# Moving setup work in the head of a kernel of two Mamba layers and a binary convolution block

## The chip, the cores and the metric

The kernel runs on one core of a Trainium2 chip. The core has five engines that work side by side and meet at semaphores: TensorE (PE in the profile), VectorE (DVE), ScalarE (ACT), GpSimd (POOL) and SyncE (SP), which here only issues DMAs. The metric is the device time of one execution in microseconds (us), lower is better. PE runs at one of two clock levels, 1.2 or 2.4 GHz; the profile gives the granted share of the full clock.

## The reference, cut to what matters

The input x is (4, 128, 32, 32) in float32. The same 131,072 values are read as 128 sequences of 32 tokens with 128 channels, twice, and sent through two Mamba layers with weights of their own; then comes a residual block of two 3x3 convolutions with binary weights.

```
def mamba(x):                                   # x: 128 sequences, 32 tokens, 128 channels
    xc, z = split(x @ W_in.T)                   # 256 channels each
    xc = silu(causal_conv4(xc, conv_w) + conv_b)
    dbc = xc @ W_x.T                            # 8 dt ranks, 16 B, 16 C
    dt = softplus(dbc[:8] @ W_dt.T + b_dt)
    A = -exp(A_log)                             # 256 x 16
    for t in tokens: h = exp(dt*A)*h + (dt*xc)*B;  y = sum_n h*C
    return ((y + xc*D_skip) * silu(z)) @ W_out.T

x = mamba1(x) + mamba2(x) + x
out = conv3x3(relu(batch_norm(x)),   mean|w0| * sign(w0))
out = conv3x3(relu(batch_norm(out)), mean|w1| * sign(w1)) + x
```

## The kernel before, in words

The tokens are cut into 8 chunks of 512. An item is one chunk in one of the two Mambas; there are 16 items, and the even ones belong to the first Mamba. Each item has 16 states, and for each state DVE makes one scan over 128 x 1024 elements. All engines follow an order that is written out by hand: each has its own program, a loop `for k in range(-1, ITEMS)` over items and in it `for s in range(NST)` over 16 slots, and tables at the top say in which slot an engine does what, for this item or ahead for the next (`prepare(k + 1, s)`). The pass k = -1 prepares item 0 and is the head's second part. An engine runs its own instructions in order.

A state goes one of two ways. In a plain state (0, 2, 4, 5, 8, 9, 11, 12) POOL makes the scan's input, u times a row of B that a DMA has spread over the partitions (`times_b`), and ACT makes the decay into a pair of PSUM banks (`plain_decays`). In a turned state (1, 3, 6, 7, 10, 13, 14, 15) ACT multiplies tokens of u by B (`products`), PE turns the products into a PSUM pair (`turn_input`), and ACT makes the decay in SBUF (`turned_decays`). There are two pairs, used in turn, so that pair n is free when scan n - 2 (or its product on DVE) is done. After the scan POOL or DVE multiplies by C (`times_c`; DVE for states 4, 5, 6, 9, 11 and 13), PE sums the states in PSUM (`sum_states`), and DVE gates the sum (`post`). Tiles of states lie in nine slots. The raw weights are staged in the upper part of these slots, so the first uses of slots 4 to 8 wait for all weights to have been transposed (`WEIGHT_GROUPS`).

The setup is a list of 22 groups (`GROUPS`): x in 8 chunks, and for each Mamba two groups of conv taps, one of z, three small ones (vectors, w_x, w_dt) and one of output weights. PE transposes a group into a PSUM bank (`transposes`), and DVE, or ACT for those in `BY_ACT`, copies it to SBUF (`setup_copy`). A group waits for the copy of the last one in its bank; `EARLY_GROUPS` says up to which group four banks are used, and two from there on. `copied(g)` is the count that says that group g is in SBUF.

Before the loop, PE, ACT and DVE make the taps, z and xc of item 0. In the pass k = -1 follow dbc (slot 6), dt (slot 7), and PE's turns of B and of u to tokens. SP issues nearly all loads in one list; behind them, in the same queue, it stores the B and C rows (`store_rows`) and spreads them in 13 DMAs (`spread_b`, `spread_c`). The raw convolution kernels (`k_raw`, two loads of 576 KB) are last in the list of loads. DVE sums their magnitudes (`magnitudes`) ahead of u (`first_u`). ACT makes their signs in slot 7 of item 0 (`kernels`), PE turns these in slots 8 to 10, and ACT copies them. `a_log(1)` makes the decay rates of the second Mamba, `skip_diagonal(1)` on DVE its diagonal of D_skip. The convolutions come behind the last item; the change does not touch them.

The order of the setup groups before:

```
GROUPS = [x_group(0), *tap_groups(0), z_group(0), *small_groups(0), out_group(0),
          *tap_groups(1), z_group(1), *small_groups(1), out_group(1), *(x_group(g) for g in range(1, TOKENS // CHUNK))]
BY_ACT = (0, 2, 17, 19, 21)
```

## Time and profile before

| what | value |
| --- | --- |
| median of 3 runs | 846.07 us (843.96 to 849.1) |
| the profiled execution | 846.57 us, its span 844.8 us |
| busy over the span | PE 766.3, DVE 750.1, ACT 725.1, POOL 713.0 us |
| start of the first scan | 33.27 us |
| mean granted clock of PE | 0.96 of full |

All times below count from the start of the span. Busy time is the time in which an engine executes something. It says nothing of what an instruction waited for; for that the timelines give, in brackets, how long the engine was idle before an instruction and what released it. In the timelines a row may merge neighbours of one kind, with their count and their time together; such a row's time runs from the start of the first to the end of the last.

### The profile page before, as it was taken

To read this page: it belongs to the slowest core of one execution; us is meant where nothing else is said; L and a number is where in the kernel's file an instruction comes from. 1 tells how busy PE (TensorE), PEld (TensorE's weight loads), DVE (VectorE), ACT (ScalarE), POOL (GpSimd) and SP (SyncE) were. 2 spreads that over 40 slices of the span, in tenths; PEclk is the share of its full clock that TensorE was granted. 3 is DMA by queue.
4 is the path that set the end of the run, shared out by engine and by line. 5 is a ranking of instruction groups with operands and counts; after the bars stand their busy time and mean duration, and the time that the engine had idled before them with its cause. 6 is when DMAs were issued, how large, how long until landed. Compare 5 with 4: busy or idle time off the path is not lost.

```text
span 844.8 us, 13105 instructions
## 1 busy us (share of the span) xinstructions
PE 766.3 (91%) x4510; PEld 380.9 (45%) x4510; DVE 750.1 (89%) x482; ACT 725.1 (86%) x1301; POOL 713.0 (84%) x337
## 2 busy tenths in 40 slices
PE   8688989998999999999999999999999897778998
PEld 4534334333434343444344434444444443437876
DVE  2798999999999999999999999999999999995241
ACT  4789999999999999999999999999999999555050
POOL 0658999999999999999999999999999999990000
PEclk9699989999999999999999999999999999999999
DMA  7807061444425252717071716362434535100001
GB/s 202 299 4 272 28 238 65 161 167 134 169 87 216 73 206 66 237 58 270 27 252 49 251 52 225 103 203 100 164 139 119 185 86 205 38 1 1 1 37 63
DMA packets 39146, 110.97 MB, mean 131 GB/s; under 512 B 7244, under 2 KB 9384, under 8 KB 39080
## 3 DMA queue, kind: packets, MB, share of 16 engines
q1 hardware_dynamic: 37724, 109.84, 37.7%
q8 instruction: 36, 0.59, 0.3%
q10 hardware_dynamic: 1356, 0.29, 0.2%
q14 instruction: 30, 0.25, 0.1%
HBM read 106.97 MB, written 3.15 MB: 130 GB/s over the span
## 4 chain that ended last, share of the span: by engine, by line
DVE 45%; issue 22%; ACT 14%; PE 13%; POOL 4%; SPq 2%; DMA 1%; DVEq 0%; ACTq 0%; POOLq 0%
DVE state L891 21%; DVE bank L891 19%; PE bank L1302 8%; ACT product L715 4%; ACT bank L691 3%; ACT state L702 3%; POOL state L595 3%; DVE state L901 2%; PE bank L1094 1%; PE bank L1087 1%; SPq L403 1%; ACT L750 1%; ACT dt L755 1%; POOL state L586 1%; DVE x_tok L913 1%
## 5 line engine op out<-in xcount | busy, mean ns | idle before, releaser
L595 POOL TENSOR_TENSOR state<-state,wide 128x1024 f32<-128x1024 f32 x161 | 377.8, 2365 | 9.1 <-DVE state L891 9.1
L586 POOL TENSOR_TENSOR state<-u,wide 128x1024 f32<-128x1024 f32 x128 | 301.4, 2367 | 10.5 <-PE bank L1094 10.5
L1094 PE MATMUL bank<-state,ident 64*64 64x512 f32 x2048 | 270.8, 640 | 4.4 <-POOL state L595 4.4
L891 DVE TENSOR_TENSOR_SCAN state<-state,bank 128x1024 f32<-128x1024 f32 x95 | 214.6, 2270 | 2.9 <-PE bank L1087 2.9
L715 ACT ACTIVATE product<-u_tok,b_tok 128x256 f32<-128x256 f32 x512 | 212.3, 496 | 1.4 <-PE bank L1087 0.9
L1087 PE MATMUL bank<-ident,product 128*128 128x128 f32 x1024 | 140.0, 281 | 57.8 <-ACT product L715 22.8
L691 ACT ACTIVATE bank<-dt,a_neg 128x512 f32<-128x512 f32 x256 | 165.4, 677 | 28.7 <-DVE state L891 17.3
L1087 PEld LDWEIGHTS bank<-ident,product 128*128 128x128 f32 x1024 | 112.5, 143 | 153.8 <-issue 97.3
L702 ACT ACTIVATE state<-dt,a_neg 128x512 f32<-128x512 f32 x256 | 166.6, 711 | 0.8 <-PE bank L1094 0.8
L891 DVE TENSOR_TENSOR_SCAN state<-bank,state 128x1024 f32<-128x1024 f32 x66 | 149.8, 2270 | 0.8 <-ACT bank L691 0.8
L891 DVE TENSOR_TENSOR_SCAN bank<-bank,state 128x1024 f32<-128x1024 f32 x62 | 141.5, 2283 | 3.7 <-ACT bank L691 2.8
L1094 PEld LDWEIGHTS bank<-state,ident 64*64 64x64 f32 x2048 | 68.7, 139 | 122.3 <-issue 110.6
L901 DVE TENSOR_TENSOR state<-bank,wide 128x1024 f32<-128x1024 f32 x95 | 116.2, 1223 | 8.3
L1073 PE MATMUL bank<-x_t,w_tap 128*128 128x512 f32 x256 | 121.7, 608 | 0.2 <-DVE w_tap L475 0.2
L891 DVE TENSOR_TENSOR_SCAN bank<-state,bank 128x1024 f32<-128x1024 f32 x33 | 75.2, 2278 | 0.0
L1073 PEld LDWEIGHTS bank<-x_t,w_tap 128*128 128x128 f32 x256 | 45.1, 190 | 63.9 <-issue 63.9
L1302 PE MATMUL bank<-wide 128*128 128x512 f32 (+1 forms) x288 | 67.4, 395 | 2.4 <-ACT wide L810 1.3
L1302 PEld LDWEIGHTS bank<-wide 128*128 128x128 f32 x288 | 54.1, 189 | 15.7 <-issue 1.7
L609 POOL TENSOR_TENSOR u<-dt,xc 128x1024 f32<-128x1024 f32 x15 | 35.5, 2364 | 2.5 <-POOL state L586 2.5
L1119 PE MATMUL bank<-x_t,w_z 128*128 128x512 f32 x64 | 32.0, 622 | 0.6 <-ACT xc L737 0.6
L1146 PE MATMUL bank<-dbc,w_dt 8*128 8x512 f32 x64 | 31.7, 613 | 0.5 <-ACT dbc L646 0.5
L1136 PE MATMUL bank<-xc,w_x 128*40 128x512 f32 x64 | 30.6, 600 | 0.0
(102 smaller groups left out, 504.6 us busy)
## 6 DMA issues: line engine op xcount, KB each, us to landing
wide<-bc_rows SPq DMA_DIRECT2D x176, 512.0 KB, 6.1
wide<-bc_rows SPq DMA_DIRECT2D x32, 256.0 KB, 3.6
x_t<-in_x_dram SPq DMA_DIRECT2D x4, 512.0 KB, 4.8
out_dram<-x_t SPq DMA_DIRECT2D x8, 256.0 KB, 2.0
k_room<-in_L_conv_w_dram SPq DMA_DIRECT2D x2, 576.0 KB, 4.8
bc_rows<-dbc SPq DMA_DIRECT2D x16, 64.0 KB, 1.6
state<-in_L_conv_W_in_dram SPq DMA_DIRECT2D x2, 256.0 KB, 3.8
x_tok<-in_x_dram ACTq DMA_DIRECT2D x1, 256.0 KB, 3.6
```

The lines of the kernel that those rows point to most:

```text
L586: pool.tensor_tensor(tile(n), u[:, :, :], over_halves(b_wide[:, PLAIN.index(s), :]), ALU.mult).then_inc(plain_input, 1)
L595: pool.tensor_tensor(tile(n), tile(n), over_halves(c_wide[:, n % NST, :]), ALU.mult).then_inc(output_pool, 1)
L609: pool.tensor_tensor(u[:, :, :], dt[m][:, :, :], xc[m][:, :, :], ALU.mult).then_inc(u_ready, 1)
L691: act.activation(pair[n % PAIRS][:, h, :], dt[k % 2][:, h, :], ACT.Exp, scale=a_neg[k % 2][:, h, s:s + 1]).then_inc(plain_decay, 1)
L702: act.activation(tile(n)[:, h, :], dt[k % 2][:, h, :], ACT.Exp, scale=a_neg[k % 2][:, h, s:s + 1]).then_inc(turned_decay, 1)
L715: act.activation(product[j % PRODUCTS][:, blk, :], u_tok[:, blk, :], ACT.Identity, scale=b_tok[k % 2][:, blk, s:s + 1]).then_inc(product_r ...
L891: dve.tensor_tensor_scan(flat(target), flat(decay), flat(source), 0.0, ALU.mult, ALU.add).then_inc(scanned, 1)
L901: dve.tensor_tensor(tile(n), pair[n % PAIRS], over_halves(c_wide[:, s, :]), ALU.mult).then_inc(output_dve, 1)
L1073: mm = pe.matmul(by_sequence(work[h]), w_tap[k % 2][:, h, tap, :], chunk_of(k, tap), start=(tap == 0), stop=(tap == KCONV - 1))
L1087: mm = pe.transpose(pair[n % PAIRS][:, h, 128 * blk:128 * blk + 128], product[j % PRODUCTS][:, blk, 128 * h:128 * h + 128], ident[:, :])
L1094: return pe.matmul(y_sum[64 * h:64 * h + 64, b, :], weights[rows, :], source[rows, h, :], start=first, stop=last)
L1302: mm = pe.matmul(by_row(bank[n])[:, dst, :], k_exact[layer][:, q, :], shifted(part, q)[:, src, 0:W], start=(q == TAP_ORDER[0] and part == ...
```

## The change

The setup list, the loads and the places of some setup work are put in another order. The first Mamba's output weights move from the eighth place of the list to the fifteenth, x chunk 1 moves to the eighth; from group 7 on two banks are used, where before four were used up to group 15. The raw kernels are loaded after the second Mamba's conv weights, and the output weights of the first Mamba go to the end of SP's list. DVE makes the magnitudes before the copy of x chunk 1, ACT the signs between the halves of xc of item 0. DVE makes all copies from group 7 on: groups 7 to 11 before the first scan, 12 to 16 behind scan 0, then one, two and two behind scans 1, 2 and 3. PE transposes group 14 behind the turns of u, 15 and 16 in the last slot of the pass k = -1, ahead of the turn for state 1, and the rest in slots 0 to 2 of item 0. The second Mamba's rates and its skip diagonal go to ACT in slots 2 and 3 of item 0. The decay of state 2 and the product for state 3 are issued at the end of the pass k = -1, the product for state 6 in slot 2.

```diff
+ACT_RATES = 2
+ACT_THIRD = 2
+ACT_DIAGONAL = 3
...
-        GROUPS = [x_group(0), *tap_groups(0), z_group(0), *small_groups(0), out_group(0),
-                  *tap_groups(1), z_group(1), *small_groups(1), out_group(1), *(x_group(g) for g in range(1, TOKENS // CHUNK))]
+        GROUPS = [x_group(0), *tap_groups(0), z_group(0), *small_groups(0), x_group(1), *tap_groups(1), z_group(1),
+                  *small_groups(1), out_group(0), out_group(1), *(x_group(g) for g in range(2, TOKENS // CHUNK))]
-        BY_ACT = (0, 2, 17, 19, 21)
-        GROUPS_FIRST, GROUPS_AT_TAPS, GROUPS_AT_DBC, GROUPS_AT_DT = range(0, 4), range(4, 7), range(7, 8), range(8, 14)
-        GROUPS_AT_B_TOK, GROUPS_AT_U_TOK = range(14, 16), range(16, 18)
-        GROUPS_INSIDE = (range(18, 20), range(20, NG))
-        WEIGHT_GROUPS = NG - (TOKENS // CHUNK - 1)
+        BY_ACT = (0, 2)
+        GROUPS_FIRST, GROUPS_AT_TAPS, GROUPS_AT_DBC, GROUPS_AT_DT = range(0, 4), range(4, 7), range(7, 8), range(8, 10)
+        GROUPS_AT_U_TOK = (range(10, 12), range(12, 15))
+        GROUPS_AHEAD = range(15, 17)
+        GROUPS_INSIDE = (range(17, 18), range(18, 20), range(20, NG))
+        COPIES_INSIDE = (range(12, 17), range(17, 18), range(18, 20), range(20, NG))
+        WEIGHT_GROUPS = NG - (TOKENS // CHUNK - 2)
...
-        EARLY_GROUPS = 16
+        EARLY_GROUPS = 7
...
             load_conv_w(sp, 1)
+            for n in range(2):
+                sp.dma_start(k_raw[n], t[f"L1_conv_w{n}"].rearrange("o i a b -> o (i a b)")).then_inc(load_k, 16)
             load_x_tokens(sp, 2)
-            load_w_out(sp, 0)
             load_w_x(sp, 1)
             load_vectors(sp, 1)
             load_w_dt(sp, 1)
             load_a_log(sp, 1)
+            load_w_out(sp, 0)
             load_w_out(sp, 1)
-            for n in range(2):
-                sp.dma_start(k_raw[n], t[f"L1_conv_w{n}"].rearrange("o i a b -> o (i a b)")).then_inc(load_k, 16)
...
+            def skip_diagonal():
+                act.wait_ge(twin_ready, 2)
+                act.wait_ge(*copied(11))
+                for h in range(HALVES):
+                    act.activation(d_diag[1][:, h, :], ident2[:, :], ACT.Identity,
+                                   scale=d_skip[1][:, h:h + 1]).then_inc(diag_ready, 1)
...
                         if k == 0 and h == 0:
                             gates(0)
+                            act.wait_ge(load_k, K_LOADS)
+                            for n in range(2):
+                                act.activation(k_sign[n], k_raw[n], ACT.Sign).then_inc(k_signed, 1)
...
-                        if NST * k + e > 0:
+                        if NST * k + e > 0 and NST * k + e != PLAIN[1]:
                             plain_decays(NST * k + e)
...
                     prepare(k + 1, s)
-                    if k == 0 and s < 3:
-                        setup_copy(act, copy, BY_ACT[s - 3], setup_act)
+                    if k == 0 and s == ACT_RATES:
+                        a_log(1)
+                    if k == 0 and s == ACT_DIAGONAL:
+                        skip_diagonal()
+                    if k < 0 and s == NST - 1:
+                        plain_decays(PLAIN[1])
+                        products(TURNED[1])
+                    if k == 0 and s == ACT_THIRD:
+                        products(TURNED[2])
                     for e in ACT_PRODUCTS.get(s, ()):
-                        if NST * k + e >= 0:
+                        if NST * k + e > TURNED[2]:
                             products(NST * k + e)
...
-            skip_diagonal(0)
+            skip_diagonal()
             scale_taps(1)
-            copies(GROUPS_AT_DBC)
             magnitudes(0)
             magnitudes(1)
+            copies(GROUPS_AT_DBC)
             first_u()
             copies(GROUPS_AT_DT)
-            skip_diagonal(1)
-            copies(GROUPS_AT_B_TOK)
+            copies(GROUPS_AT_U_TOK[0])
...
-                    if k == 0 and s < 3:
-                        setup_copy(dve, dve.tensor_copy, 16 + 2 * s, setup_dve)
...
                     if k >= 0:
                         times_c(n)
+                    if k == 0 and s < len(COPIES_INSIDE):
+                        copies(COPIES_INSIDE[s])
...
+                    if k < 0 and s == NST - 1:
+                        for g in GROUPS_AHEAD:
+                            transposes(g)
...
-                        for slot, groups in ((PE_DBC, GROUPS_AT_DBC), (PE_DT, GROUPS_AT_DT),
-                                             (PE_B_TOK, GROUPS_AT_B_TOK), (PE_U_TOK[1], GROUPS_AT_U_TOK)):
+                        for slot, groups in ((PE_DBC, GROUPS_AT_DBC), (PE_DT, GROUPS_AT_DT), (PE_U_TOK[0], GROUPS_AT_U_TOK[0]),
+                                             (PE_U_TOK[1], GROUPS_AT_U_TOK[1])):
```

## Rows read from the trace of the kernel before

**Rows 1.** By stretch: length, busy PE PEld DVE ACT POOL, PEclk, DMA share, GB/s.

```profile
0.00:33.00 33.00, 26.41 (x103) 16.18 (x104) 15.71 (x31) 17.66 (x27) 8.89 (x16) 0.83 0.77 229
33.00:87.40 54.40, 44.85 (x248) 22.08 (x247) 44.58 (x26) 50.37 (x93) 39.23 (x18) 0.91 0.46 164
...
353.00:397.00 44.00, 41.79 (x256) 18.90 (x255) 43.42 (x26) 42.65 (x78) 43.77 (x21) 0.96 0.46 157
```

**Rows 2.** Timeline of DVE: start, time, engine, line, operation, [idle before, releaser].

```profile
21.47 2.61 DVE L863 TENSOR_REDUCE k_abs<-k_room 128x1 f32<-128x1152 f32 x2 [2.37 <-DMA k_room<-in_L_conv_w_dram]
24.00 1.21 DVE L858 TENSOR_TENSOR u<-dt,xc 128x1024 f32<-128x1024 f32 x1
...
32.66 0.69 DVE L475 COPY x_t<-bank 128x512 f32<-128x512 f32 x1 [1.42 <-PE bank L1028]
33.27 2.28 DVE L891 TENSOR_TENSOR_SCAN state<-bank,state 128x1024 f32<-128x1024 f32 x1
...
38.30 2.28 DVE L891 TENSOR_TENSOR_SCAN state<-state,bank 128x1024 f32<-128x1024 f32 x1
...
47.25 2.27 DVE L891 TENSOR_TENSOR_SCAN bank<-bank,state 128x1024 f32<-128x1024 f32 x1
```

**Rows 3.** Timeline of ACT in the head and at the signs.

```profile
16.47 0.69 ACT L737 ACTIVATE xc<-bank,vectors 128x512 f32<-128x512 f32 x1 [2.85 <-PE bank L1073]
...
19.08 1.28 ACT L750 ACT_TABLE_LOAD   x1
...
20.37 1.45 ACT L755 ACTIVATE dt<-bank,vectors 128x512 f32<-128x512 f32 x2
...
25.60 1.30 ACT L691 ACTIVATE bank<-dt,a_neg 128x512 f32<-128x512 f32 x2 [1.89 <-POOL dt L611]
...
61.63 2.20 ACT L670 ACTIVATE k_room<-k_room 128x1152 bf16<-128x1152 f32 x2
```

**Rows 4.** Timeline of POOL, its first products with B.

```profile
25.48 6.98 POOL L586 TENSOR_TENSOR state<-u,wide 128x1024 f32<-128x1024 f32 x3
```

**Rows 5.** Timeline of SP's queue: start of the issue, its time, what it loads.

```profile
3.90 0.85 SPq L371 DMA_DIRECT2D x_tok<-in_x_dram  x1
4.79 6.70 SPq L403 DMA_DIRECT2D state<-in_L_conv_W_out_dram  x2
11.53 0.60 SPq L383 DMA_DIRECT2D state<-in_L_conv_W_x_dram  x1
...
15.63 1.07 SPq L492 DMA_DIRECT2D k_room<-in_L_conv_w_dram  x2
19.08 0.33 SPq L508 DMA_DIRECT2D bc_rows<-dbc  x1
21.65 7.24 SPq L513 DMA_DIRECT2D wide<-bc_rows  x13
```

**Rows 6.** Chain that ended last, first issue of output weights: start, time, what.

```profile
4.79 6.05 SPq L403
```

**Rows 7.** Timeline of PE.

```profile
28.91 1.06 PE L1162 MATMUL bank<-ident,u 128*128 128x128 f32 x4
...
33.27 3.07 PE L1073 MATMUL bank<-x_t,w_tap 128*128 128x512 f32 x4
36.19 1.03 PE L1087 MATMUL bank<-ident,product 128*128 128x128 f32 x8
...
52.68 3.68 PE L1119 MATMUL bank<-x_t,w_z 128*128 128x512 f32 x4 [0.62 <-ACT xc L737]
```

**Rows 8.** Busy time in stretches of 2 us, columns as in Rows 1.

```profile
22.00:24.00 2.00, 0.72 (x5) 0.30 (x2) 2.00 (x3) 1.67 (x3) 0.00 (x0) 0.50 0.44 143
...
36.00:38.00 2.00, 1.78 (x14) 1.36 (x13) 0.30 (x1) 2.00 (x6) 2.00 (x2) 1.00 1.03 420
```

**Rows 9.** The spreads of line 513 in the head: time from issue to landing.

```profile
DMA to landing us min/median/max: 3.1/9.4/14.7
```

**Rows 10.** DMA issues up to 40 us: the rest of x, median us to landing.

```profile
x_tok<-in_x_dram SPq DMA_DIRECT2D x1, 0.5 KB, 10.4
```

More of the change, by code:

```diff
@@ L663, in a_log @@
                 act.wait_ge(a_ready, m + 1)
+            def skip_diagonal():
[4 more added lines that the diff above has]
+                                   scale=d_skip[1][:, h:h + 1]).then_inc(diag_ready, 1)
             def kernels(s):
-                if s == AT_KERNELS[0] - 1:
-                    act.wait_ge(load_k, K_LOADS)
-                    for n in range(2):
-                        act.activation(k_sign[n], k_raw[n], ACT.Sign).then_inc(k_signed, 1)
                 if s in AT_KERNELS[:2]:
@@ L759, in prepare @@
                         plain_decays(0)
-                        a_log(1)
                 if s == ACT_B_TOK:
@@ L838, in scale_taps, with skip_diagonal @@
                                       ALU.mult).then_inc(taps_ready, 1)
-            def skip_diagonal(m):
+            def skip_diagonal():
                 dve.wait_ge(twin_ready, 2)
-                dve.wait_ge(*copied(4 if m == 0 else 11))
+                dve.wait_ge(*copied(4))
                 for h in range(HALVES):
-                    dve.tensor_scalar(d_diag[m][:, h, :], ident2[:, :], d_skip[m][:, h:h + 1], None,
+                    dve.tensor_scalar(d_diag[0][:, h, :], ident2[:, :], d_skip[0][:, h:h + 1], None,
                                       ALU.mult).then_inc(diag_ready, 1)
@@ L1246, in _ @@
                                     transposes(g)
-                    if k == 0 and s < 2:
+                    if k == 0 and s < 3:
                         for g in GROUPS_INSIDE[s]:
```

## The prediction

> **What bounds the kernel now.** I read the views in this order. First the busy time by stage [rows 1]. The third row is a stretch of the middle of the kernel: of 44.0 us, DVE is busy 43.42, POOL 43.77, ACT 42.65. Two engines are full and a third almost, so nothing that the change does can shorten a Mamba item once the pipeline runs. The first row, up to 33 us, is the head: no engine is full, DVE works 15.71 of 33. The second row is the first item, up to the first scan of item 1: 54.4 us where the middle takes 44, with DVE at 44.58 and POOL at 39.23. So the kernel has slack in two places, the head and some 10 us of the first item, and the change touches these two and nothing behind. If the first item ends G us sooner with all engines' lags alike, the kernel ends G sooner. The sum looks for G.
>
> Second, DVE in the head [rows 2]. Its first scan starts at 33.27, though what that scan needs is there earlier: the decay at 26.9 (25.60 + 1.30) [rows 3] and the input at about 27.8, a third of POOL's 6.98 from 25.48 [rows 4]. DVE was held by its own queue: u waits behind the magnitudes, which had waited 2.37 for the raw kernels and end at 24.08; then come nine copies and the second diagonal, the last copies held by PE's transposes. Third, SP [rows 5, 6]: the output weights sit 6.70 in issue, the raw kernels come last at 15.63, and SP is free for the store of the B and C rows at 19.08. Fourth, PE and its clock [rows 7, 8]: at 22 to 24 it runs at half, 1.2 of 2.4 GHz, and at 36 to 38 at full again. Four projection passes from 33.27 take 3.07; four transposes at 28.91 take 1.06, while eight around the return of the clock take 1.03.
>
> **The change, up to the first scan.** The raw kernels are issued some 11 us sooner, behind the first stage's weights. Their 1.18 MB take at most 5.2 us at the head's mean 229 GB/s [rows 1]; from their issue at 15.63 to the magnitudes at 21.47 went 5.8 with all latency. I take 4.2, so that they land near 12. Sign waits for them between the two halves of xc: ACT sits idle there for 2.85 until 16.47 [rows 3]. Two Signs cost 2.20 (the row at 61.63) and fit, with 0.65 to spare: price zero; if the kernels land past 14.2, each us late is one on the path. The magnitudes (2.61) go to DVE behind the scaling of the second taps, in its idle time before u: price zero. So u follows dt's end at 21.82 and is done at 23.05 instead of 25.2.
>
> In the row at 61.63 Sign follows without a table load, with the exp table active [rows 3]. The Trainium skill (ScalarE: Activation LUTs, section "Table sets: the hidden batching unit") says that cheap functions stand in every set, and names relu, copy, identity and abs but not sign; were sign missing from the silu set, loads would be added. No row here shows Sign with silu's table; this is a rival below.
>
> SP now issues the raw kernels and the rest of x ahead of everything of the second Mamba. The blocked issue, freed at 10.84 before [rows 6], is freed later by the 4.2, near 15.1. What follows it took 4.1 (11.53 to 15.63); with two more output-weight pieces (0.65 each) and the blocked one off it is 4.7, so SP is free near 19.8 and the store goes out 0.7 later than 19.08. In exchange no raw kernels move just ahead of it. I take 0.5 for the first broadcast: issued at 21.65 before, landed 3.1 later [rows 9], so 25.25 now. Bounds: nothing, if the queue drains faster; 4, if SP is freed only when the rest of x has landed (3.90 + 10.4 + 4.2 = 18.5 [rows 5, 10], + 4.7 = 23.2).
>
> POOL's first product then runs from 25.25 to 27.6 (a third of 6.98). The decay is ready at 25.0: ACT was free at 23.7 and waited 1.89 for u [rows 3], which it no longer does. PE's turns of u come earlier too, since the copy of B no longer waits behind second-Mamba copies: first turn 25.3 to 26.3, then z and vectors, copied by DVE near 27.1. **First scan at 27.7, 5.6 sooner.**
>
> **From the first scan to the fifth.** Here much of the 5.6 is given back. PE's queue now holds, in order: the first output weight, which waits for a copy that DVE makes only behind scan 0; two projections of item 1; the second output weight and x chunk 2; then the turn for state 1, on which scan 1 waits. Behind 27.7: scan 2.2 (2.28 less the overlap), copy 0.2, so PE goes on at 30.1. At half clock: 0.6 for two transposes, 3.07 for the projections (the same four passes as in [rows 7]), 1.6 for six transposes, 2.0 for the eight of the turn: scan 1 at 37.3. At full clock half of each: 33.8. Before, the clock was back after some three microseconds of projections [rows 7, 8]; these now start near 30.7, so I take its return near 33: **scan 1 at 35.4, 2.9 sooner** than 38.30.
>
> Then DVE carries five x copies between scans 1 and 4. Each costs 0.61 (32.66 to the scan at 33.27). Three scans and five copies: 6.6 + 3.05 = 9.65, against 8.95 before (38.30 to 47.25, with one copy and waits). **Scan 4 at 45.05, 2.2 sooner.** ACT's three x copies are gone, which only widens its waits; its new work, the second rates (moved) and the skip diagonal (two activations; bounds nothing and, by the 0.65 that each decay of eight times the columns takes [rows 3], 1.3), falls into its wait for scan 2 and costs nothing; without that cover it costs up to 1.3. POOL's product for state 4 now waits for the transposes of the second output weight, near 34 instead of 30. Seven products of 2.33 from there end near 50, and the next waits for a slot that PE's first sum frees behind z, so this costs nothing; should PE's sums come early, it costs up to 4 on POOL.
>
> **To the end of the first item.** The turn for state 6 follows scan 4 and its product: 45.05 + 3.5, so that z of item 1 starts at 49.6, against 52.68, where PE waited 0.62 for xc: 3.1 sooner. z took 3.68 for four passes, the half clock again [rows 7]; I leave it. Up to dbc's copy all is about 3.0 sooner. Then the two Signs (2.20) are missing on ACT. The decays and dt come 5 sooner, but the copies of the binary kernels wait for PE's transposes, behind dt's matmuls, a turn and two sums, which are only 3 sooner; of the 2.2, I keep 1.1 (bounds 0 and 2.2). A last turn behind PE's sums costs 0.3. G = 3.0 + 1.1 - 0.3 = 3.8.
>
> **The sum.** The profiled execution took 846.57 with its span of 844.8; 846.57 - 3.8 = 842.8. The median shown is 0.5 lower: 846.07 - 3.8 = **842.3 us**, 0.45% less. About 0.5%, 4.2 us, is what a measurement of this kernel can tell from no change; the runs before lie 5 us apart.
>
> **Rivals.**
> 1. The clock is full from scan 0 on and z meets no slow stretch: scan 1 at 33.8, z in 1.9 instead of 3.68. Then DVE's own scans bind and G is the forecast's 3.8 and most of the 1.6 and of a part of z's 1.8: 5.5, so 840.6. For it: real projections come earlier in PE's queue. Against: similar gaps in PE's work lie around them.
> 2. The clock stays at half through the second Mamba's transposes: scan 1 at 37.3, x transposes between the scans slow DVE by another 1.5 to 2.5, scan 4 near 48.4, 1.1 later than before. The missing Signs bring back 2: G = 1, 845.1. For it: with transposes alone at 28.91 the clock stayed at half.
> 3. Sign needs a table of its own beside silu's: two loads of 1.28 [rows 3], 2.56 + 2.20 - 2.85 = 1.9 later for xc, dt and all behind: G = 1.9, 844.2.
> 4. The other side: the store of the B and C rows is held in SP's queue behind second-Mamba loads. Each us beyond the 0.5 delays scan 0 by as much, and all that follows. At the bound of 4 the gain is 0.3; from 4.3 on it is a loss, from 8.5 on one of over 0.5%. With the four output-weight pieces moving ahead of the store (another 2 to 4) it is about 6 to 8: 848 to 850. Against it: before, with the raw kernels ahead of it, the store landed 2.57 after its issue.
>
> **How the numbers follow.** The forecast 0.47 (its own range 841.0 to 844.3), rival 1 0.23, rival 2 0.10, rival 3 0.08, rival 4 0.12. The range leaves out the fast tail of rival 1 and the worse half of rival 4: 839.3 to 847.0. Faster by over 0.5% means below 841.8: nearly all of rival 1 and some two fifths of the forecast, 0.41. Slower means above 850.3: the tail of rival 4 and the spread of the runs, 0.10. The rest is 0.49.
>
> **What would show it.** Signs between the gates and the second xc with no table load, xc still near 16.5; magnitudes over by 18; u at 21.9; the store at 19.8 and the first POOL product at 25.3; first scan near 27.7, second near 35.4, fifth near 45; ten setup copies on DVE behind scans 0 to 3; the first scan of item 1 near 83.6 instead of 87.4; middle stages of 44 us as before. I am wrong if the store leaves SP past 21, if PE's clock returns elsewhere, or if later items give back what the first gained.

## The result, and the profile after

The changed kernel took 842.92 us (median of 20 runs, 840.53 to 845.12), the kernel before 846.41 in the same runs (843.96 to 850.09). The ratio is 0.9955, interval 0.9944 to 0.9967: 3.5 us less, where 3.8 was forecast. The profiled execution took 842.96 with a span of 841.1, against 846.57 and 844.8: 3.6 less. So the two traces stand about as the two medians do. That they do is in part chance: a second execution of either kernel, below, took 2.4 to 2.7 us less than the one traced here.

By stage, in the columns of [rows 1], the kernel after; the last two rows are stretches of 2 us around the first projections, as in [rows 8]:

```profile
0.00:33.00 33.00, 27.31 (x97) 16.17 (x98) 14.74 (x28) 21.81 (x32) 6.61 (x15) 0.88 0.73 229
33.00:83.50 50.50, 42.14 (x250) 20.96 (x249) 44.62 (x28) 44.92 (x86) 41.00 (x19) 0.94 0.50 177
...
349.50:393.50 44.00, 40.55 (x256) 18.66 (x255) 43.42 (x26) 42.65 (x78) 43.77 (x20) 1.00 0.48 157
...
32.00:34.00 2.00, 2.00 (x4) 0.90 (x3) 0.00 (x0) 2.00 (x6) 0.00 (x0) 0.50 1.02 393
34.00:36.00 2.00, 2.00 (x12) 1.39 (x11) 0.69 (x2) 2.00 (x4) 0.58 (x1) 0.71 1.03 420
```

The middle stage is as in [rows 1], to the second digit on DVE, ACT and POOL: the dense part gives and takes nothing. The second row ends at 83.5, 0.4 ahead of the first scan of item 1: from 33 us to that scan it is 50.9 us where it was 54.4, 3.5 less. DVE is busy in it as long as before (44.62 and 44.58), though not with the same work: scan 0 now lies ahead of 33 us, and setup copies take its time here. Between 32 and 34 DVE and POOL do nothing at all: a new hole, and PE works through it at 0.50 of its clock (1.2 GHz).

DVE's timeline after, to be read against [rows 2]:

```profile
22.87 1.23 DVE L875 TENSOR_TENSOR u<-dt,xc 128x1024 f32<-128x1024 f32 x1 [2.33 <-ACT dt L766]
...
27.83 0.42 DVE L479 COPY w_z<-bank 128x256 f32<-128x256 f32 x1 [2.54 <-PE bank L1044]
...
28.24 2.28 DVE L907 TENSOR_TENSOR_SCAN state<-bank,state 128x1024 f32<-128x1024 f32 x1
...
35.28 0.42 DVE L479 COPY w_out<-bank 128x256 f32<-128x256 f32 x1 [3.42 <-PE bank L1044]
...
36.67 2.29 DVE L907 TENSOR_TENSOR_SCAN state<-state,bank 128x1024 f32<-128x1024 f32 x1 [0.25 <-PE bank L1103]
...
46.21 2.29 DVE L907 TENSOR_TENSOR_SCAN bank<-bank,state 128x1024 f32<-128x1024 f32 x1
...
56.81 2.28 DVE L907 TENSOR_TENSOR_SCAN state<-state,bank 128x1024 f32<-128x1024 f32 x1
...
69.03 2.30 DVE L907 TENSOR_TENSOR_SCAN bank<-bank,state 128x1024 f32<-128x1024 f32 x1 [2.06 <-ACT bank L699]
...
83.92 2.29 DVE L907 TENSOR_TENSOR_SCAN state<-bank,state 128x1024 f32<-128x1024 f32 x1 [0.83 <-ACT bank L699]
```

The first scan starts 5.03 sooner than before (28.24 for 33.27), the second 1.63 sooner (36.67 for 38.30), the fifth 1.04 (46.21 for 47.25), and the first of item 1 3.47 (83.92 for 87.39). From there to the last scan little changes hands: it starts at 752.45, before at 756.11, 3.66 sooner. So of a gain of 5.03 in the head, 3.40 are lost between scans 0 and 1, where DVE waits 3.42 for PE, another 0.59 up to scan 4, and 2.43 are won between scan 4 and item 1.

These 2.43 are mostly waits of DVE that are gone (5.37 in all before, 3.13 after). Before, DVE had these between scan 4 and item 1, besides two short ones (0.24 and 0.82) that are there after the change too:

```profile
59.37 2.29 DVE L891 TENSOR_TENSOR_SCAN state<-state,bank 128x1024 f32<-128x1024 f32 x1 [1.46 <-PE bank L1087]
...
65.55 2.30 DVE L891 TENSOR_TENSOR_SCAN bank<-bank,state 128x1024 f32<-128x1024 f32 x1 [1.72 <-ACT bank L691]
...
72.50 2.30 DVE L891 TENSOR_TENSOR_SCAN bank<-bank,state 128x1024 f32<-128x1024 f32 x1 [1.13 <-ACT bank L691]
```

After, the scan that waited 1.46 for the turn behind z (59.37 before, 56.81 after) waits for nothing, and of the two waits for ACT one of 2.06 is left.

PE after, to be read against [rows 7]; the first row is transposes of the first stage's weights:

```profile
5.79 2.26 PE L1044 MATMUL bank<-ident,state 128*128 128x128 f32 x10
...
26.28 1.09 PE L1178 MATMUL bank<-ident,u 128*128 128x128 f32 x4 [2.85 <-ACT b_tok L650]
...
31.19 3.62 PE L1089 MATMUL bank<-x_t,w_tap 128*128 128x512 f32 x4
...
35.53 1.04 PE L1103 MATMUL bank<-ident,product 128*128 128x128 f32 x8
...
50.88 1.89 PE L1135 MATMUL bank<-x_t,w_z 128*128 128x512 f32 x4
```

Four projection passes take 3.62, all at the lower clock, and the second output weight and the turn for state 1 stand behind them: that is DVE's 3.42. z, which took 3.68 before [rows 7], now takes 1.89, at the full clock. This is so in every trace of the case: z takes 3.50 to 3.68 in the four with the old order of groups and 1.89 to 1.99 in the nine with the new one, and from scan 4 to dbc's copy, with z between them, it is 13.89 and 13.72 in two executions of the kernel before and 12.02 and 12.01 in two of the changed kernel. No run changes the clock at z alone, so what keeps it up there is not shown.

ACT after, to be read against [rows 3]; the last row is the first copy of the binary kernels:

```profile
13.98 0.60 ACT L731 ACTIVATE gate<-bank 128x512 f32<-128x512 f32 x1 [0.26 <-PE bank L1135]
14.47 2.21 ACT L750 ACTIVATE k_room<-k_room 128x1152 bf16<-128x1152 f32 x2
17.42 0.69 ACT L745 ACTIVATE xc<-bank,vectors 128x512 f32<-128x512 f32 x1 [0.74 <-PE bank L1089]
...
58.23 0.57 ACT L650 ACTIVATE dbc<-bank 40x512 f32<-40x512 f32 x1
...
66.72 1.02 ACT L650 ACTIVATE k_t<-bank 128x1024 bf16<-128x1024 bf16 x1 [1.09 <-PE bank L1058]
```

The two signs stand right behind a gate, with no table load before or between them, and xc still waits 0.74 for PE behind them: they lie wholly in the gap.

SP's queue after, to be read against [rows 5]:

```profile
3.72 0.95 SPq L489 DMA_DIRECT2D k_room<-in_L_conv_w_dram  x2
...
5.79 7.58 SPq L386 DMA_DIRECT2D state<-in_L_conv_W_x_dram  x1
...
15.61 2.57 SPq L406 DMA_DIRECT2D state<-in_L_conv_W_out_dram  x4
20.04 0.34 SPq L512 DMA_DIRECT2D bc_rows<-dbc  x1
```

POOL after:

```profile
24.95 4.66 POOL L590 TENSOR_TENSOR state<-u,wide 128x1024 f32<-128x1024 f32 x2 [0.55 <-DMA wide<-bc_rows]
35.41 2.36 POOL L590 TENSOR_TENSOR state<-u,wide 128x1024 f32<-128x1024 f32 x1 [5.80 <-PE bank L1044]
```

SP has issued its last load at 18.18 and is idle until dbc is copied; the store leaves at 20.04, 2.62 behind the start of the second xc, as before (19.08 behind 16.47: 2.61). POOL's third product waits 5.80 for the transposes of the second output weight.

### The profile page after: what moved, and what is told of

Its sections match the earlier page's. It is cut to its first block, busy times and chain, and to the rows that moved or that the text cites. A ratio compares the mean times of both kernels' runs of the same rounds, so it can differ in the third digit from the quotient of the medians.

```text
span 841.1 us, 13103 instructions
## 1 busy us (share of the span) xinstructions
PE 759.0 (90%) x4510; PEld 379.1 (45%) x4510; DVE 749.2 (89%) x483; ACT 724.1 (86%) x1300; POOL 713.0 (85%) x337
## 4 chain that ended last, share of the span: by engine, by line
DVE 47%; issue 22%; PE 17%; ACT 12%; POOL 2%; DVEq 0%; ACTq 0%; POOLq 0%
DVE state L907 22%; DVE bank L907 19%; PE bank L1321 8%; ACT product L723 3%; ACT bank L699 3%; PE bank L1110 3%; ACT state L710 3%; DVE state L917 2%; PE bank L1089 2%; PE bank L1103 2%; POOL state L599 1%; PE bank L1044 1%; DVE x_tok L929 1%; ACT L761 1%; DVE k_room L929 1%
## 5 line engine op out<-in xcount | busy, mean ns | idle before, releaser
L1110 PE MATMUL bank<-state,ident 64*64 64x512 f32 x2048 | 263.2, 624 | 0.5 <-POOL state L599 0.5
L1089 PEld LDWEIGHTS bank<-x_t,w_tap 128*128 128x128 f32 x256 | 45.2, 191 | 65.9 <-issue 62.9
L1321 PE MATMUL bank<-wide 128*128 128x512 f32 (+1 forms) x288 | 67.4, 396 | 2.4 <-ACT wide L827 1.3
L613 POOL TENSOR_TENSOR u<-dt,xc 128x1024 f32<-128x1024 f32 x15 | 35.4, 2362 | 2.5 <-POOL state L590 2.5
L1135 PE MATMUL bank<-x_t,w_z 128*128 128x512 f32 x64 | 30.2, 593 | 0.0
```

The source lines that it names most:

```text
L613: pool.tensor_tensor(u[:, :, :], dt[m][:, :, :], xc[m][:, :, :], ALU.mult).then_inc(u_ready, 1)
L1089: mm = pe.matmul(by_sequence(work[h]), w_tap[k % 2][:, h, tap, :], chunk_of(k, tap), start=(tap == 0), stop=(tap == KCONV - 1))
L1110: return pe.matmul(y_sum[64 * h:64 * h + 64, b, :], weights[rows, :], source[rows, h, :], start=first, stop=last)
L1321: mm = pe.matmul(by_row(bank[n])[:, dst, :], k_exact[layer][:, q, :], shifted(part, q)[:, src, 0:W], start=(q == TAP_ORDER[0] and part == ...
```

## The experiments

The start of the second xc of item 0 differs from execution to execution by up to a microsecond (16.47 to 17.52 in the thirteen traces), in the old order as in the new one. It goes with the ten first transposes: at most 16.97 where they took 1.25 or 1.26, 17.09 where they took 1.44, and at least 17.34 where they took 1.81 to 2.26. Where a head is compared, the figure is therefore the time from that xc to the first scan of item 1: 70.9 before (16.47 to 87.39), 66.5 after (17.42 to 83.92).

**The raw kernels and signs alone.** The kernel before, its group order kept; only the load, the magnitudes and the signs move.

```diff
             load_conv_w(sp, 1)
+            for n in range(2):
+                sp.dma_start(k_raw[n], t[f"L1_conv_w{n}"].rearrange("o i a b -> o (i a b)")).then_inc(load_k, 16)
             load_x_tokens(sp, 2)
...
-            copies(GROUPS_AT_DBC)
             magnitudes(0)
             magnitudes(1)
+            copies(GROUPS_AT_DBC)
```

> The kernel before with the raw kernels loaded early, magnitudes and signs made in the head's gaps; the order of the setup groups stays. Theory (the gain needs both halves): u 2.1 us sooner, the nine copies and the diagonal follow it 2 sooner, first scan near 31.2 instead of 33.27, and the two Signs (2.20) are gone from item 0; 2.0 of the first and about 1 of the second reach the end of the item: 843.3 to 844.5, some 2.5 us under the kernel before. Rival (the kernels carry the whole gain): 842.5 to 843, as the changed kernel. Rival (the signs' place brings nothing, the copies hold the scan as before): 845.5 to 846.5.

Measured: 843.44 (11 runs) beside 844.86, ratio 0.9981 [0.9971, 0.9990]: the time of the theory (843.3 to 844.5). From xc to item 1 it took 67.4. DVE in it:

```profile
14.20 2.61 DVE L862 TENSOR_REDUCE k_abs<-k_room 128x1 f32<-128x1152 f32 x2
...
22.83 1.23 DVE L857 TENSOR_TENSOR u<-dt,xc 128x1024 f32<-128x1024 f32 x1 [2.82 <-ACT dt L754]
...
26.41 3.50 DVE L844 TENSOR_SCALAR d_diag<-ident,vectors 128x64 f32<-128x64 f32 x2
...
32.19 2.28 DVE L890 TENSOR_TENSOR_SCAN state<-bank,state 128x1024 f32<-128x1024 f32 x1
```

u now follows dt, as in the whole change, but the first scan is still at 32.19, a microsecond later than the theory had it: the copies of the second Mamba and its diagonal, which alone takes 3.50 here, stand ahead of it.

**The group order alone.** The changed kernel with the raw kernels last in the list of loads again, the magnitudes right ahead of u and the signs in slot 7 of item 0: the edits above and below, taken back.

> The changed kernel with the raw kernels loaded last again, the magnitudes right ahead of u and the signs in slot 7 of item 0: the new order of groups alone. Theory: u at 24 to 25.2, first scan near 30, second near 38.5, and the Signs cost about 1 in item 0 again: 845 to 846, within 1.5 us of the kernel before. Rival (the order of groups carries the gain): 843 to 843.8.

Measured: 842.07 (5 runs), ratio 0.9967 [0.9955, 0.9979], 66.7 from xc to item 1. The expectation (845 to 846) fell; the rival, that the order carries the gain, is nearer, though the time is under its 843 to 843.8 too. DVE shows why:

```profile
20.56 2.60 DVE L881 TENSOR_REDUCE k_abs<-k_room 128x1 f32<-128x1152 f32 x2
23.07 1.21 DVE L876 TENSOR_TENSOR u<-dt,xc 128x1024 f32<-128x1024 f32 x1
```

The magnitudes no longer wait for the raw kernels (2.37 before [rows 2]): these are issued at 14.74, 0.89 sooner, as SP's blocked issue now ends at 9.88, and they are there by 20.56. So u comes only 0.20 later than in the whole change (23.07 for 22.87). Each part alone is a gain clear of noise against the kernel before, 0.33% for the order of the groups and 0.19% for the raw kernels and signs, and the two overlap: together it is 0.36 to 0.45%. Which part is larger, and what the second adds to the first, the intervals do not tell apart.

**The signs back in slot 7.** The rest of the change kept.

```diff
             def kernels(s):
+                if s == AT_KERNELS[0] - 1:
+                    act.wait_ge(load_k, K_LOADS)
+                    for n in range(2):
+                        act.activation(k_sign[n], k_raw[n], ACT.Sign).then_inc(k_signed, 1)
...
                             gates(0)
-                            act.wait_ge(load_k, K_LOADS)
-                            for n in range(2):
-                                act.activation(k_sign[n], k_raw[n], ACT.Sign).then_inc(k_signed, 1)
```

> The changed kernel with only the two Signs back in slot 7 of item 0. The term in the sum was 1.1 of their 2.20. Theory: dbc's copy as in the changed kernel (58.2), dt 2.2 later, first scan of item 1 some 1.1 later than 83.9; time 0.8 to 1.5 us over the changed kernel. Rival (ACT is the bound of the first item's second half, all counts): 2.2 over. Rival (ACT waits for TensorE anyway): 0 to 0.4 over.

Measured: 843.73 (12 runs, 841.44 to 846.01), ratio 0.9987 [0.9972, 1.0002]; the changed kernel, in other runs, gave 842.92 above and 842.80 below. ACT in it:

```profile
57.92 0.57 ACT L650 ACTIVATE dbc<-bank 40x512 f32<-40x512 f32 x1
58.40 2.20 ACT L682 ACTIVATE k_room<-k_room 128x1152 bf16<-128x1152 f32 x2
...
66.95 1.02 ACT L650 ACTIVATE k_t<-bank 128x1024 bf16<-128x1024 bf16 x1
```

From dbc to the first copy of the binary kernels it is 9.03 (57.92 to 66.95), after the change 8.49 (58.23 to 66.72), where 1.09 of it is a wait for PE that is not there here. To the first scan of item 1 it stays so (26.24 and 25.69 from dbc). So of 2.20 that ACT is spared, 0.54 reach the end in this execution. But in it PE's lower clock fell on this very stretch (62.5 to 65.9). In the second execution of the changed kernel, below, it did not:

```profile
56.87 0.57 ACT L650 ACTIVATE dbc<-bank 40x512 f32<-40x512 f32 x1
...
64.28 1.02 ACT L650 ACTIVATE k_t<-bank 128x1024 bf16<-128x1024 bf16 x1
```

This is 7.41, with no wait for PE, and 24.61 from dbc to item 1, so 1.63 of the 2.20 reach the end. The other traces bear it out: 9.02 to 9.05 in all five with the signs in slot 7, 6.92 to 7.41 in five with the signs early, and 8.38 to 8.49 in the three with the signs early and the lower clock on PE's work in this stretch. The medians say 0.8 to 0.9, with intervals that overlap.

**PE kept busy before the turn of u.** Three matmuls whose result nobody reads (the bank is overwritten) go into PE's queue where it waits for u; nothing of the computation changes.

```diff
                     if s == PE_U_TOK[j]:
+                        if k == 0 and j == 0:
+                            for _ in range(3):
+                                pe.matmul(bank[2], w_tap[0][:, 0, 0, :], xc[0][:, 0, :])
```

> The changed kernel with three more projections of 128x512 on TensorE, written to a bank that nobody reads, between its turns of B and its wait for u and B (2.85 us of idle there). It tells what the clock costs between scans 0 and 1. Theory (the half clock costs 1.9 there, 3.62 for the four passes that take 1.9 at full clock): granted clock 1.00 from 24 to 36, the four passes in about 1.9, scan 1 near 34.5 instead of 36.67, and 1 to 2 us less in all. Rival (the clock falls anyway, or other work binds): scan 1 unchanged within 0.5 and the time too; should the added passes hold the turns of u, scan 0 up to 1 later.

Measured: 840.63 (5 runs), ratio 0.9942 [0.9929, 0.9956]. PE in it:

```profile
22.70 4.36 PE L1173 MATMUL bank<-xc,w_tap 128*128 128x512 f32 x6
...
30.90 1.89 PE L1089 MATMUL bank<-x_t,w_tap 128*128 128x512 f32 x4
```

and DVE:

```profile
28.16 2.28 DVE L907 TENSOR_TENSOR_SCAN state<-bank,state 128x1024 f32<-128x1024 f32 x1
...
33.05 0.43 DVE L479 COPY w_out<-bank 128x256 f32<-128x256 f32 x1 [1.52 <-PE bank L1044]
...
34.43 2.29 DVE L907 TENSOR_TENSOR_SCAN state<-state,bank 128x1024 f32<-128x1024 f32 x1 [0.25 <-PE bank L1103]
```

The six passes run from 22.7 to 26.9, and from 25.8 on the clock is full, where it came back at 35.1 after the change. The projections take 1.89 for 3.62, DVE's wait of 3.42 falls to 1.52, and scan 1 comes 6.27 behind scan 0 instead of 8.43. In the second execution of the changed kernel, below, this was 7.67. So the lower clock gives back 1.4 to 2.2 us between scans 0 and 1, as the theory had it. For the whole kernel this is less sure. By the medians it is 2.2 to 2.3 less than the changed kernel, by the ratios 1.1 to 1.9, and the intervals overlap; two of the five runs (838.71 and 839.10) lie under all 32 of the changed kernel. From xc to item 1 it is 65.0, 1.5 less than in the execution above and 0.3 more than in the second one.

**The changed kernel again.**

> The changed kernel itself once more, on the chip of its variants, to compare them with. Both theories: some 3 to 4.5 us under the kernel before. It also tells whether the first item ends at 66.5 behind the second xc of item 0 again (70.9 in the kernel before), and how far single executions differ by where the clock's half stretches fall.

Measured: 842.80 (12 runs) beside 844.89, ratio 0.9964 [0.9946, 0.9983]: 2.1 less by the medians and 3.0 by the ratio, which is not formed from the medians, where 3 to 4.5 were expected. The profiled execution took 840.54, 2.4 less than the one shown above, of the same program. In it xc starts at 16.84, scans 0, 1 and 4 at 27.66, 35.33 and 44.86 and item 1 at 81.48, 2.44 sooner than above; the last scan is 2.40 sooner. The granted clock, in the columns of [rows 1]:

```profile
32.00:34.00 2.00, 2.00 (x8) 0.95 (x7) 0.05 (x1) 2.00 (x6) 0.00 (x0) 0.75 1.03 408
34.00:36.00 2.00, 1.66 (x16) 1.42 (x13) 1.74 (x3) 2.00 (x4) 1.92 (x1) 1.00 1.02 406
```

Here the clock is back at about 33, where the execution above had it back at 35.1. The 32 runs of the changed kernel so far lie in three bunches: ten from 840.5 to 841.0, thirteen from 842.6 to 843.1, nine from 844.4 to 845.1, with nothing between. The two executions that were traced, from the first and the second bunch, differ up to item 1 alone: 0.6 up to xc, with the first transposes; 0.8 between scans 0 and 1, with the return of the clock; and 1.1 between scan 4 and item 1, where each has one stretch at the lower clock, here at 70.7 to 74 behind the copies of the binary kernels, above at 62.5 to 65.9 ahead of them. The third bunch was not traced. A head of 64.6 from xc to item 1, as here, is as short as that with the extra matmuls: if these help, it is over many runs and not in every execution.

**The turn ahead of the projections.** PE does the second output weight, x chunk 2 and the turn for state 1 first, the two projections of item 1 behind them.

```diff
                         for g in GROUPS_INSIDE[s]:
                             transposes(g)
+                    if k == 0 and s == 0:
+                        project(1, 0)
+                        project(1, 1)
...
                     for ahead, part in PE_TAPS.get(s, ()):
-                        if k + ahead > 0:
+                        if k >= 0:
                             project(k + ahead, part)
```

> The changed kernel with the two projections of item 1 (four passes) moved from ahead of the turn for state 1 to behind x chunk 3 in slot 0 of item 0. Theory (the projections in TensorE's queue give back what the head gained): scan 1 at 34.8 instead of 36.67, since the transposes and the turn still run at the half clock; of the 1.9, the chunks that now come behind the projections take 1.2 again, so scan 4 0.7 sooner and the time 0.5 to 1 under the changed kernel. Rival (only the clock matters, and without projections it stays at half longer): scan 1 as before, scan 4 up to 1 later, time equal or 1 over.

Measured: 840.59 (6 runs, 840.16 to 841.92), ratio 0.9951 [0.9939, 0.9963]. Scans 0, 1 and 4 start at 27.79, 34.40 and 43.93, and item 1 at 81.53, 64.6 behind xc, though the clock stayed at half until 36.5. Scan 1 is 6.61 behind scan 0 instead of 8.43 and 7.67. So it was these projections in PE's queue that stood ahead of scan 1; with the extra matmuls added, below, moving them takes it from 6.27 to 5.06 at the full clock as well. Beside the changed kernel of the same runs the time is 2.2 less by the medians and 1.1 by the ratios, with intervals that overlap. Its fastest run is only 0.4 under the fastest of the changed kernel; what it lacks are runs at 843 and 845.

**Three x copies back on ACT.** ACT copies chunks 3, 5 and 7 in slots 1 to 3, to spare DVE time between the scans.

```diff
-        BY_ACT = (0, 2)
+        BY_ACT = (0, 2, 17, 19, 21)
...
                     prepare(k + 1, s)
+                    if k == 0 and 1 <= s <= 3:
+                        setup_copy(act, copy, BY_ACT[s + 1], setup_act)
```

> The changed kernel with x chunks 3, 5 and 7 copied by ACT in slots 1 to 3 of item 0, as the kernel before had it. Theory (five copies at 0.61 lie on DVE's path between scans 1 and 4): scan 2 0.6 sooner, scan 3 1.2, scan 4 1.8 sooner, near 44.4, and 1.2 to 1.8 us less in all. Rival (ACT is the bound behind scan 4, or TensorE's projections are): scan 4 sooner but the first scan of item 1 within 0.4 of the changed kernel, time equal.

Measured: 843.45 (12 runs), ratio 0.9976 [0.9959, 0.9993], item 1 at 84.84, 68.4 behind xc. The theory, scan 4 near 44.4 and 1.2 to 1.8 less in all, fell; the time cannot be told from the changed kernel's (842.80). ACT in it:

```profile
36.77 0.61 ACT L650 ACTIVATE x_t<-bank 128x512 f32<-128x512 f32 x1 [3.36 <-PE bank L1046]
...
42.38 0.61 ACT L650 ACTIVATE x_t<-bank 128x512 f32<-128x512 f32 x1 [2.56 <-PE bank L1046]
...
45.10 1.28 ACT L699 ACTIVATE bank<-dt,a_neg 128x512 f32<-128x512 f32 x2
```

and DVE:

```profile
46.48 2.30 DVE L909 TENSOR_TENSOR_SCAN bank<-bank,state 128x1024 f32<-128x1024 f32 x1 [1.15 <-ACT bank L699]
```

A copy on ACT costs 0.61, but it stands in ACT's order and waits for PE's transposes, 3.36 and 2.56, with the rates, the products and the decay for state 4 behind it; scan 4 then waits 1.15 for that decay. A second stretch at the lower clock (39 to 43), which neither trace of the changed kernel has there, made PE's transposes late in this execution, so the waits are not the copies' doing alone.

**Combinations.** First all three of these edits together:

> The changed kernel with the added projections of the warm kernel, the item's own projections behind the turn, and x chunks 3, 5 and 7 on ACT. Theory (the three costs between scan 0 and scan 4 are separate): scan 1 near 33, scan 4 near 41, first scan of item 1 near 79.5, and 4 to 5 us under the changed kernel, a ratio near 0.990 to the kernel before. Rival (behind scan 4 another chain binds, ACT's or TensorE's): scan 4 near 41 but the first scan of item 1 not below 81, 1.5 to 2.5 under the changed kernel.

Measured: 840.79 (6 runs), ratio 0.9956 [0.9942, 0.9969]; scans 1 and 4 at 33.84 and 42.36, item 1 at 80.71, 63.4 behind xc, yet the last scan at 750.37: from item 1 to the last scan it took 669.66 where the version with the extra matmuls takes 668.53, so that what the head won beyond that version was given back later. It was given back in the last item, which took 47.26 up to its last scan where the version with the extra matmuls took 45.69. The rival's time held (2.0 under the changed kernel by the medians), though item 1 came at 80.71 and not above its 81. Then the extra matmuls and the turn first, without the x copies:

> The changed kernel with the three added projections of the warm kernel and the item's own projections behind the turn for state 1; the x copies stay on DVE. Theory (the two gains before scan 1 add, as the copies by ACT spoiled the kernel with all three): scan 1 near 33, scan 4 near 42.6, first scan of item 1 near 80.3, 1 us or more under the warm kernel, ratio to the kernel before near 0.993. Rival (behind scan 4 ACT and TensorE bind whatever the head gives): first scan of item 1 at 81 to 82 and the time within 0.5 us of the warm kernel.

Measured: 840.31 (7 runs, 838.70 to 843.11) beside 846.10, ratio 0.9931 [0.9908, 0.9954]: the lowest ratio of all, though its interval and that of the extra matmuls alone overlap. It takes 5.8 us off the kernel before, and its median is 2.5 to 2.6 under those of the changed kernel, whose intervals its own overlaps at the edge. Between theory and rival it leaves the matter open: under the version with the extra matmuls it is 0.3 by the medians, as the rival had it, and 0.9 by the ratios, near the theory; item 1 came at 80.72, but the last item took 47.19. Scan 1 starts at 33.73 and scan 4 at 43.27. Scan 0 came at 28.67 instead of sooner, since the extra passes ran partly at the lower clock (4.54 for six) and held the turn of u until 27.41.

**The extra matmuls in the kernel before**, ahead of the transposes of group 12.

```diff
             def transposes(g):
                 what, which, sources, cols, _, _ = GROUPS[g]
+                if g == 12:
+                    pe.wait_ge(dt_ready, HALVES)
+                    for _ in range(3):
+                        pe.matmul(work[1], w_tap[0][:, 0, 0, :], xc[0][:, 0, :])
```

> The kernel before with three more projections on TensorE in its 3.2 us of idle behind dt, written to a bank that is overwritten next. It tells whether the clock alone would have given the old order its time. Theory (in the old order DVE's queue holds scan 0, the clock only the stretch from 31 to 36.5): granted clock full from 24 on, first scan within 0.8 of 33.27, scan 1 about 1.3 sooner than 38.30, and 0.5 to 1.5 us less in all. Rival (most of what the change gains is a matter of the clock): 3 us or more under the kernel before.

Measured: 847.40 (12 runs, 842.12 to 851.98), ratio 1.0006 [0.9983, 1.0028]: no gain that can be told; theory and rival both had one. Scan 1 starts at 35.53 instead of 38.30, but a second execution of the kernel before, below, has it at 35.92 without the edit. DVE in it shows a wait in the first item and two in the last:

```profile
40.78 0.69 DVE L475 COPY x_t<-bank 128x512 f32<-128x512 f32 x1 [2.98 <-PE bank L1032]
...
732.08 0.69 DVE L933 TENSOR_TENSOR x_t<-x_t,bank 128x512 f32<-128x512 f32 x1 [1.41 <-PE bank L1189]
...
744.16 0.69 DVE L933 TENSOR_TENSOR x_t<-x_t,bank 128x512 f32<-128x512 f32 x1 [3.65 <-PE bank L1189]
```

The clock fell to half at 37.8 instead, and DVE waits 2.98 for x transposes. Even so item 1 stands 68.5 behind xc, within the spread of the kernel before (68.0 and 70.9). The execution lost its time at the end: in the last item the clock is at half from 720.5 to 727.3 and from 734.1 to 741, and that item takes 49.46 up to its last scan, where both executions of the kernel before take 45.8. So this edit does not give the old order the clock's time. It does not show that the clock has no part in the change's gain: z ran at the lower clock here too (3.53), and at the full one in every version of the new order.

**The kernel before again**, one execution.

> The kernel before itself, a second profile. In its first one the clock rose before the first taps, and the second xc of item 0 began at 16.47; in the changed kernel's, at 16.84 and 17.42. Theory (this differs from execution to execution and not by the change): xc between 16.4 and 17.5, and the first scan of item 1 at 70.9 plus or minus 1.5 behind it. Rival (the early load of the raw kernels makes the head late): xc at 16.4 to 16.6 again.

Measured: 843.87; xc at 16.80, scans 0, 1 and 4 at 31.98, 35.92 and 44.86, item 1 at 84.83, 68.0 behind xc. The xc of 16.80 is with the theory and against the rival. That the clock rose early in the first profile rests on the length of PE's first passes (four transposes of x took 0.61 before and 1.06 after the change); the granted clock reads 1.00 from 2 us on in both. The kernel before has its own spread, 68.0 to 70.9 in two executions; the changed kernel has 64.6 to 66.5. So single heads tell no less than 3 us, and the comparison of the change rests on the medians.

Set beside the changed kernel's second execution, this one also tells where the gain arises. Its scan behind z waits, as in the first trace of the kernel before; the changed kernel's has no such wait in either:

```profile
56.80 2.29 DVE L891 TENSOR_TENSOR_SCAN state<-state,bank 128x1024 f32<-128x1024 f32 x1 [1.28 <-PE bank L1087]
```

Scan 4 starts at 44.86 in both, with xc at 16.80 and 16.84: of the 4.32 by which scan 0 is sooner nothing is left there. Item 1 is 3.35 sooner all the same, 1.71 up to dbc's copy and 1.64 behind it. So what both pairs of executions share is the gain behind scan 4 (2.43 and 3.35), and what the head gives beyond it is between nothing and 1, or 2 if counted from xc.

## Why the prediction was right

The time (846.07 x 0.9955 = 842.3 for 842.3), the size of the gain (3.5 to 3.7 for 3.8) and the order of the steps held. The way the gain is split did not, and its errors cancelled, which is luck. Of the 3.8, the forecast had 2.2 up to scan 4, 0.8 from there to dbc's copy and 0.8 behind it. The first pair of executions has 1.04, 1.87 and 0.56, the second 0.00, 1.71 and 1.64.

**The loads.** Raw kernels early enough, signs in the gap, magnitudes over by 18 (14.24 to 16.85), u right behind dt: all held. The xc that should have stood near 16.5 came at 17.42; the rows of PE put most of this on ten transposes of the first stage, which took 2.26 where the trace before has 1.25; in the second execution of the changed kernel they took 1.26, and xc came at 16.84. The step on SP was wrong in its working: 19.08 was never SP's time but that of dbc's copy, and the blocked issue was freed 2.5 later (13.37), not 4.2. SP was free at 18.18, so the store was not late at all: the 0.5 taken for it was nothing, and rival 4 did not happen. POOL began at 24.95 (25.25 forecast).

**Scan 0 at 28.24 (27.7).** The 0.5 is the later xc: u ended about 1.0 later than forecast, the first turn ran 26.28 to 27.37 instead of 25.3 to 26.3, and the copy of z's weights behind it held the scan. In the second execution, with xc at 16.84, scan 0 came at 27.66.

**Scan 1 at 36.67 (35.4).** The order in PE's queue and the wait of DVE came as worked out; what differs is where the clock returns. The forecast had it near 33 after some three microseconds of projections; it returned at 35.1, and in the second trace at 33.0, as forecast. Behind scan 0 the forecast had 7.7, with 6.1 and 9.6 as bounds for the full and the half clock; measured were 8.43, 7.67, and 6.27 with the clock held up. With the clock held up, rival 1 was thus made in full, and gave a ratio of 0.9942, or 841.2 on 846.07, where 840.6 had been worked out. Of its two conditions the second, that z meets no slow stretch, came true in the changed kernel itself. Rival 2 did not happen.

**Scan 4 at 46.21 (45.05).** Three scans and five copies took 9.54 (9.65 forecast). Giving the copies to ACT gained nothing that can be told, so their place on DVE was no loss. ACT's rates lay ahead of its wait of 2.80 for scan 2, its diagonal just behind that wait (43.08), and POOL's product for state 4 came at 35.41 (near 34 forecast), all without a row that waits for them. But the forecast took the kernel before as its first trace had it, with scan 4 at 47.25; its second trace has 44.86, as has the changed kernel's, so the 2.2 sooner is not there in that pair.

**z at 50.88 (49.6).** It began 1.28 later than forecast, and took 1.89 where the forecast left 3.68. It ended near 52.8; the forecast's was 53.3. This term the forecast left as it was ("I leave it"), and it was the mis-sized one: z is 1.6 to 1.8 shorter in every trace of the new order, and that made up for what was missing up to scan 4. dbc's copy came 2.91 sooner (61.14 to 58.23; 3.0 forecast), and 1.71 sooner in the second pair.

**The signs.** 1.1 was kept of 2.20; the traces show 0.54 where the lower clock falls on PE's work behind dbc and 1.63 where it does not, the medians 0.8 to 0.9. They had no table load, so rival 3 fell. The page of the Trainium skill named in the prediction (ScalarE: Activation LUTs, "Table sets: the hidden batching unit") doesn't list sign among the cheap functions of every set; here it ran behind silu, 2.21 for two, as behind exp.

**The end.** Item 1 at 83.92 (83.6), the middle at 44 us as forecast.

## What to carry to other kernels

Work moved out of a head pays only up to the next queue that runs in order: follow the first freed instruction to what it waits for next, here PE's projections ahead of a turn, and put those behind it too. A stage that the change was to leave alone can carry the gain: here z ran at the full clock instead of the lower one, and only a second trace of either kernel showed that this gain stays while the head's need not. Before a delay is charged to a queue, look whether its next instruction waits for the queue or for data. Work that spares a busy engine some tenths (the x copies) gains little on an engine on which it stands, waiting, ahead of work that others need. Where the runs of a program fall in bunches, a median of five or six runs tells how many fell into which bunch as much as it tells a change.

## What was not expected of the hardware

- Runs of one program fall in bunches 2 us apart, and in the two executions traced, from two of the bunches, TensorE's lower level falls at different places. In the head, the first transposes took 1.25 or 2.26 in different executions of work that nothing had touched. An item that holds a stretch of 6.8 us at the lower clock took 45.4 to 45.6, others of the same kind 44.1 to 44.3 (in six traces). The last item, up to its last scan, took 45.7 to 45.8 in ten traces and 47.2 to 49.5 in three, which had three stretches at the lower clock in it instead of two, or two of 6.8 us and a short one.
- Six passes in PE's idle time, 4.36 us of them, brought the clock back at 25.8, where without them it came back at 35.1 and 33.0; the median of the whole kernel was some 2 us lower, with intervals that overlap. In the old order the clock fell at 37.8 with such passes, and nothing that can be told was saved.
- In the same place of the program, z ran at the lower clock in all four traces of the old order (3.50 to 3.68) and at the full one in all nine of the new order (1.89 to 1.99).
- The two products of 128x64 for a skip diagonal took 2.62 to 3.50 on DVE while POOL multiplied, 0.42 on DVE ahead of POOL's first product (at 11.75 in the kernel before), and 0.57 on ACT while POOL multiplied.
